# One transformer layer on one core: a prologue in another order, masks added inside the gate matmul, and half of the MLP's down projection placed in the first attention units

**Trace summary.** The page is one execution under the profiler, slowest core; times in us unless marked ns, Lnnn a source line. Parts: engine busy times, 40 slices in busy tenths (PEclk is TensorE's granted clock), DMA queues, the critical chain, the costliest instruction groups (busy, mean ns, idle before and its releaser), DMA issues.

```text
span 1268.9 us, 38958 instructions
## 1 busy us (share of the span) xinstructions
PE 1225.7 (97%) x15776; PEld 795.8 (63%) x15776; DVE 1182.7 (93%) x654; ACT 867.7 (68%) x1982; POOL 1140.2 (90%) x811
## 2 busy tenths in 40 slices
PE   4998899999999999999998999999999999999997
PEld 3456566666666666666665666666666666666665
DVE  4544899999999999999998999999999999999997
ACT  2524677777777677777775677777777777777774
POOL 3413999999999999999997999999999999999996
PEclk8898999999999999999998999999999999999999
DMA  2330011000011010100011010000001010000100
GB/s 77 71 93 14 15 37 35 35 27 26 35 45 64 24 40 35 35 30 25 34 46 54 29 44 35 29 24 35 35 35 67 27 45 35 32 29 27 35 28 18
DMA packets 32980, 47.76 MB, mean 38 GB/s; under 512 B 14368, under 2 KB 18592, under 8 KB 32928
## 3 DMA queue, kind: packets, MB, share of 16 engines
q1 hardware_dynamic: 32352, 45.95, 10.6%
q10 hardware_dynamic: 576, 1.06, 0.3%
HBM read 26.03 MB, written 4.19 MB: 24 GB/s over the span
## 4 chain that ended last, share of the span: by engine, by line
PE 74%; POOL 14%; issue 6%; DVE 3%; ACT 1%; DMA 1%; POOLq 0%; SPq 0%; DVEq 0%
PE context_bank L921 19%; PE scores L865 17%; PE normalizers L932 17%; PE scores L895 14%; POOL hid L448 10%; PE scores L847 2%; DVE mx L722 2%; PE scores L840 1%; POOL rr L433 1%; POOL newton L426 1%; POOL hid L453 1%; DMA x_sb<-x 1%; PE context_bank L829 1%; PE normalizers L829 1%; PE scores L792 1%
## 5 line engine op out<-in xcount | busy, mean ns | idle before, releaser
L448 POOL TENSOR_TENSOR hid<-ex 128x1024 f32<-128x1024 f32 x256 | 603.4, 2357 | 60.4 <-ACT ex L561 58.7
L722 DVE TENSOR_REDUCE mx<-scores 128x128 bf16<-128x2048 f32 x256 | 584.3, 2282 | 18.6 <-PE scores L865 18.6
L730 DVE TENSOR_TENSOR ex<-ex,normalizers 128x2048 f32<-128x2048 f32 x251 | 571.3, 2276 | 3.0 <-ACT normalizers L532 3.0
L921 PE MATMUL context_bank<-ex,v_st 128*32 128x128 f32 x8192 | 379.4, 283 | 1.7 <-DVE ex L738 1.7
L453 POOL TENSOR_TENSOR hid<-hid 128x512 f32<-128x512 f32 x256 | 327.1, 1278 | 20.1
L865 PE MATMUL scores<-q_st,k_st 72*128 72x128 bf16 x4096 | 327.4, 221 | 2.6 <-ACT ex L555 0.9
L865 PEld LDWEIGHTS scores<-q_st,k_st 72*128 72x128 bf16 x4096 | 232.6, 98 | 113.7 <-issue 90.8
L932 PE MATMUL normalizers<-hid,ident 128*128 128x128 f32 x2048 | 298.3, 289 | 3.7 <-POOL hid L453 2.6
L932 PEld LDWEIGHTS normalizers<-hid,ident 128*128 128x128 f32 x2048 | 249.8, 192 | 53.4 <-issue 48.6
L921 PEld LDWEIGHTS context_bank<-ex,v_st 128*32 128x32 f32 x8192 | 179.6, 109 | 163.2 <-issue 106.3
L895 PE MATMUL scores<-mx,neg_ident 128*128 128x512 bf16 x1024 | 266.9, 383 | 11.3 <-DVE mx L722 7.3
(11 more groups left out here) (116 smaller groups left out, 302.3 us busy)
## 6 DMA issues: line engine op xcount, KB each, us to landing
k_st<-k_parts SPq DMA_DIRECT2D x64, 288.0 KB
v_st<-v_pad SPq DMA_DIRECT2D x64, 256.0 KB, 2.4
q_st<-q_parts SPq DMA_DIRECT2D x48, 96.0 KB
k_parts<-ex SPq DMA_DIRECT2D x12, 128.0 KB, 2.2
q_parts<-ex SPq DMA_DIRECT2D x12, 128.0 KB, 2.2
x_sb<-x SPq DMA_DIRECT2D x4, 256.0 KB, 6.0
out<-hid SPq DMA_DIRECT2D x4, 256.0 KB, 2.6
w_sb<-w ACTq DMA_DIRECT2D x1, 640.0 KB, 7.6
```

Source lines behind the costliest of these rows:

```text
L448: pool.tensor_tensor(sum2[:, j % 2, :], e[:, 0:1024], e[:, 1024:2048], ALU.add).then_inc(s_pair, 1)
L722: dve.tensor_reduce(mx[:, par, :], all_heads(par), AX.X, ALU.max).then_inc(s_m, 1)
L730: dve.tensor_tensor(e, e, r, ALU.mult).then_inc(s_p, 1)
L921: ins = pe.matmul(ps_c[32 * jj:32 * jj + 32, P * s:P * s + P], v_st[:, (k // QS) % 2, h, :], ex[:, k % EBUF, P * h:P * h + P], start=False ...
```

**Starting point.**

| | before |
|---|---|
| median of 3 runs | 1272.82 us |
| profiled execution, its own time | 1270.69 us |
| span of its records | 1268.9 us |
| TensorE busy | 1225.7 us (97%) |
| VectorE busy | 1182.7 us (93%) |
| GpSimd busy | 1140.2 us (90%) |
| ScalarE busy | 867.7 us (68%) |
| granted TensorE clock, mean | 0.988 |

**Task.**

```python
xn = layernorm(x)                                   # 2048 x 128
Q, K, V = heads(xn @ Wq.T + bq), heads(xn @ Wk.T + bk), heads(xn @ Wv.T + bv)
attn = softmax(Q @ K.T / sqrt(8), axis=heads)       # 16 heads of 8
a = (attn @ V) @ Wo.T + bo
topw, topi = top_k(sigmoid(xn @ gate_w.T + lb_bias), 2)
topw = topw / (topw.sum(-1) + 1e-8)
for e in range(8):                                  # 64 hidden rows each
    m = topi == e
    wmean = (topw * m).sum() / max(m.sum(), 1)
    y = (silu(xn @ gate[e].T) * (xn @ up[e].T)) @ down[e].T
    out += where(m.any(-1), y * wmean, 0)
out += (silu(xn @ sg.T) * (xn @ su.T)) @ sd.T       # shared, 128 hidden rows
result = x + a + out
```

**Change tried.** The layer norm works in two halves of eight token tiles, and TensorE's projections of the first half stand ahead of the second half's transposes. The routing's means over tokens, the copy of the selection and the second bf16 parts stand between the first ten MLP tiles, which come in a new order: the shared tile of chunks 0 and 1 first, then their expert tiles, then chunks 2 and 3. The mask no longer has a bank of its own: a matmul of 8 rows with -2^40 adds it into the gate's bank ahead of Silu, for the experts that a token did not choose. The mean weight is multiplied into the down weights once, by ScalarE. The gate has three banks and the up projection three. The down projections of chunks 2 and 3 are cut into quarters of 128 tokens: one stands ahead of the first unit, seven inside units 0 to 6. VectorE zeroes half of `v_pad`; the MLP's weights load after the third part of x; two buffers of the loop lie in other tensors of the prologue.

```diff
+        QK_BANK = {(0, 0): 2, (0, 1): 3, (1, 0): 4, (1, 1): 5, (2, 0): 6, (2, 1): 2, (3, 0): 3, (3, 1): 4}
+        V_BANK = (5, 6, 0, 1)
+        LOGITS, SELT, SMALL = 7, 7, 6
+        GATE_BANK, UP_BANK = (2, 3, 0), (5, 4, 1)
+        DOWN_BANK = (7, 6, 7, 7)
+
+
+        SHARED = HT - 1
+        TILES = [(0, SHARED), (1, SHARED)] + [(c, p) for c in range(2) for p in range(SHARED)] + \
+                [(c, p) for c in range(2, 4) for p in range(HT)]
+
+
...
+        SUMS, MEANS, SPREAD, FOLD = 7, 7, 9, 9
...
-            pool.affine_select(out=sel_pat_bf[:, :].rearrange("e (b c) -> e b c", c=I),
-                               in_=sel_pat_bf[:, :].rearrange("e (b c) -> e b c", c=I),
-                               compare_op=ALU.not_equal, fill=1.0, base=0, pattern=[[-1, E], [0, I]],
-                               channel_multiplier=1).then_inc(s_const, 1)
+            pool.affine_select(out=far_pat[:, :, :], in_=far_pat[:, :, :], compare_op=ALU.not_equal,
+                               fill=-FAR, base=0, pattern=[[-1, E], [0, I]], channel_multiplier=1
+                               ).then_inc(s_const, 1)
...
+            std(0)
+            transposed(0)
+            transposed(1)
+            std(1)
+            act.preload_act_table_set("natural_log_exp_and_others")
+            act.wait_ge(s_wa, 32)
+            first_parts(0)
+            transposed(2)
+            transposed(3)
+            second_part(0)
+            second_part(1)
+            act.wait_ge(s_lb, 1)
+            act.activation(rt[:, 1], rt[:, 0], ACT.Exp, scale=-1.0).then_inc(s_le, 1)
+            for c in range(1, 4):
+                first_parts(c)
+            act.preload_act_table_set("silu_and_others")
+
...
+                if n == FOLD:
+                    act.wait_ge(s_wc, 1)
+                    act.wait_ge(s_wm, 32)
+                    for i in range(SHARED):
+                        act.mul(down_sb[:, i, :], down_sb[:, i, :], weight_of[:, i:i + 1]
+                                ).then_inc(s_fold, 1)
...
+            for half in range(2):
+                tiles = range(8 * half, 8 * half + 8)
+                h = slice(8 * half, 8 * half + 8)
+                for t in tiles:
+                    if t % 4 == 0:
+                        dve.wait_ge(s_x[t // 4], 16)
+                    note(dve.bn_stats(stats[:, t, :], x_sb[:, t, :]))
...
+            def hidden(n):
+
+                c, p = TILES[n]
                 if c >= 2:
                     dve.wait_ge(s_dn, c - 1)
-                for p in range(HT):
-                    n = HT * c + p
-                    dve.wait_ge(s_silu, n + 1)
-                    dve.wait_ge(s_um, n + 1)
-                    routed = p < HT - 1
-                    dst = gu[:, n % 2, :] if routed else hid[:, c % 2, p, :]
-                    ins = dve.tensor_tensor(dst, silu[:, n % 2, :], bank[2 + n % 2], ALU.mult)
-                    ins.then_inc(s_g2 if routed else s_h, 1)
-                    if routed:
-                        dve.wait_ge(s_g2, (HT - 1) * c + p + 1)
-                        dve.scalar_tensor_tensor(hid[:, c % 2, p, :], gu[:, n % 2, :],
-                                                 weight_of[:, p:p + 1], bank[4 + n % 2],
-                                                 ALU.mult, ALU.mult).then_inc(s_h, 1)
-                if c == 1:
+                dve.wait_ge(s_silu, n + 1)
+                dve.wait_ge(s_um, n + 1)
+                dve.tensor_tensor(hid_of(c, p), silu[:, n % 2, :], bank[UP_BANK[n % 3]], ALU.mult
+                                  ).then_inc(s_g2, 1)
+
+            def add_mlp(c, count):
+
+                dve.wait_ge(s_dn, count)
+                rows = x_sb[:, 4 * c:4 * c + 4, :].rearrange("p t d -> p (t d)")
+                dve.tensor_tensor(rows, rows, bank[DOWN_BANK[c]], ALU.add).then_inc(s_base, 1)
+
...
+                if isinstance(u, int) and u == 2:
+                    add_mlp(2, 3)
                 if exists(u - LAG):
                     probabilities(u - LAG, j - LAG)
+                if isinstance(u, int) and u == 6:
+                    add_mlp(3, 4)
...
+            transposes(0)
+            transposes(1)
+            pe.wait_ge(s_wa, 32)
+            project_qk(0)
+            logits(0)
+            logits(1)
+            project_v(0)
+            project_v(1)
+            transposes(2)
+            transposes(3)
+            logits(2)
+            logits(3).then_inc(s_lg, 1)
+            for c in range(1, 4):
+                project_qk(c)
+            project_v(2)
+            project_v(3)
+
...
+            def down_tile(c, t):
+
                 for p in range(HT):
-                    n = HT * c + p
-                    if n >= 2:
-                        pe.wait_ge(s_silu, n - 1)
-                    tok = xnT[:, 512 * c:512 * c + 512]
-                    pe.matmul(bank[n % 2], w_sb[:, C_G + P * p:C_G + P * p + P], tok,
-                              start=True, stop=True).then_inc(s_gate, 1)
-                    if n >= 2:
-                        pe.wait_ge(s_h, n - 1)
-                    if p < HT - 1:
-                        pe.matmul(bank[4 + n % 2], sel_pat_bf[:, P * p:P * p + P],
-                                  selT[:, 512 * c:512 * c + 512], start=True, stop=True)
-                    pe.matmul(bank[2 + n % 2], w_sb[:, C_U + P * p:C_U + P * p + P], tok,
-                              start=True, stop=True).then_inc(s_um, 1)
-                    if n == 0:
-
-                        pe.wait_ge(s_mw, 1)
-                        for i in range(HT - 1):
-                            ins = pe.matmul(bank[7][:, 8 + i:9 + i],
-                                            sel_pat[:, :, :].rearrange("e b c -> e (b c)")[:, P * i:P * i + P],
-                                            wm[:, 2:3], start=True, stop=True)
-                        ins.then_inc(s_wh, 1)
-                if c >= 1:
-                    down(c - 1)
-
+                    ins = pe.matmul(bank[DOWN_BANK[c]][:, P * t:P * t + P],
+                                    hid_of(c, p)[:, P * t:P * t + P], down_sb[:, p, :],
+                                    start=(p == 0), stop=(p == HT - 1))
+                if t == 3:
+                    ins.then_inc(s_dn, 1)
+
...
+                gate = pe.matmul(bank[GATE_BANK[n % 3]], w_sb[:, C_G + P * p:C_G + P * p + P], tok,
+                                 start=True, stop=(p == SHARED))
+                if p < SHARED:
+
+                    pe.wait_ge(s_selc, c + 1)
+                    gate = pe.matmul(bank[GATE_BANK[n % 3]],
+                                     far_pat[:, :, :].rearrange("e b c -> e (b c)")[:, P * p:P * p + P],
+                                     selT[:, 512 * c:512 * c + 512], start=False, stop=True)
+                gate.then_inc(s_gate, 1)
+                wait(pe, s_g2, n - 2)
+                pe.matmul(bank[UP_BANK[n % 3]], w_sb[:, C_U + P * p:C_U + P * p + P], tok,
+                          start=True, stop=True).then_inc(s_um, 1)
+                if n == 0:
+
+                    pe.wait_ge(s_sel, 1)
+                    for cc in range(4):
+                        for t in range(4):
+                            ins = pe.matmul(bank[SELT][32 * cc:32 * cc + E, P * t:P * t + P],
+                                            sel[:, 4 * cc + t, :], neg_ident[:, :],
+                                            start=True, stop=True)
+                    ins.then_inc(s_selT, 1)
...
+                if n + 1 == tiles_through(1):
+                    pe.wait_ge(s_fold, SHARED)
+                    pe.wait_ge(s_selc, 4)
+                    down_ready(0)
+                    for t in range(4):
+                        down_tile(0, t)
+                elif n + 1 == tiles_through(2):
+                    down_ready(1)
+                    for t in range(4):
+                        down_tile(1, t)
...
+            down_ready(2)
+            down_tile(2, 0)
+
+
+            def mlp_rest(u):
+
+                if u == 3:
+                    down_ready(3)
+                c, t = divmod(u + 1, 4)
+                down_tile(2 + c, t)
...
+                if isinstance(u, int) and u < CTX_LAG:
+                    mlp_rest(u)
```

More of the change, by code:

```diff
@@ L295, in _, with parts_out @@
                              ).then_inc(s_x[c], 16)
+            sp.wait_ge(s_x[2], 16)
+            sp.dma_start(w_sb[:, C_G:C_ALL], w_in[:, C_G:C_ALL]).then_inc(s_wm, 16)
             sp.dma_start(down_sb[:, :, :], down_in).then_inc(s_wm, 16)
-            for c in range(4):
+            def parts_out(c):
                 for parts, dram, s, n in ((k_parts, k_parts_dram, s_wk, 2 * c + 1),
@@ L306, in _ @@
                         ).then_inc(s[c], 16)
+            for c in range(4):
+                parts_out(c)
             def parts_of(dram, tile):
@@ L354, in store @@
                 sp.dma_start(dst, o_sb[:, :, :]).then_inc(s_out, 16)
-            for c in range(4):
+            sp.wait_ge(s_vs, 16)
+            sp.wait_ge(s_wk[0], 16 * PARTS)
```

(163 more changed lines are left out.)

160 lines of the change are left out of this document (77 added, 83 removed).

**Predicted.** VectorE sets the attention loop's pace, about 4.5 us per unit, untouched by the change, so only the prologue can move. Terms -13 + 3 - 7.4 + 2 = -15.4 us give 1257.4 us, range 1251 to 1263.

**After the run.** The edit saved 1.6% of the run time.

The changed kernel takes 1252.49 us (median of four runs, 1249.53 to 1255.94) where the kernel before takes 1272.81 us in the same comparison: a ratio of 0.9843, 95% interval 0.9817 to 0.9869, 20.3 us less. The profiled execution of the changed kernel took 1252.56 us, its span 1250.8 us.

A forecast was written before the change was run, and what follows sets the result against it.

The forecast's parts named there:

- Start of the tiles: Prologue before the first gate matmul: the first MLP tile starts near 29.5 us instead of 42.61, a gain of 13 us.
- normalising in halves: Prologue, layer norm ahead of TensorE's first work at 16.46 us: halves should start TensorE some 6 us earlier.
- evictions by ScalarE would hold the first tile: Prologue: with means and value evictions moved between tiles, ScalarE's evictions of Q and K hold the first tile, near 29.5 us.
- The tiles: 20 MLP tiles and two down chunks, 56.04 us before: selection transposes and a wait for folded mean weights add 3 us.
- From the tiles to the units: Tiles' end to first subtraction, 11.11 us before: seven of eight down quarters leave, about 3.7 us remains, gain 7.4 us.
- The units: First attention units: each quarter may run 0.2 us over, one addition falls where VectorE is full, plus 2 us.

**Why the prediction was right, with a gain too small by a quarter.**

**The cause.** The forecast was 1257.4 us, within 1251 to 1263; the kernel took 1252.49. The gain was made ahead of the attention units, where TensorE works in order. From 20.07 us to the last up projection, which ends at 85.81 us, it now stands 1.6 us in all for work of other engines, and seven of the eight quarters of the last two down projections have left the stretch behind it. The first MLP tile starts at 28.84 us, not 42.61 (13.8 us), and the end of the last up projection lies 3.3 us before the first subtraction of the maximum, not 11.1 (7.8 us). Putting the routing means back ahead of the first tile cost 9.3 us at that tile and 6.5 us of time (1258.97 us); putting back both the whole layer norm and the early load of the MLP's weights cost 6.5 us at the tile and 3.7 us of time (1256.23 us); putting the last two down projections back ahead of the units cost 6.2 us by unit 10 and 3.0 us of time (1255.53 us). By unit 10 (the maximum of the eleventh unit, after which all kernels run the same units) these three come to 22.7 us, against 20.4 that the change gained; they overlap a little. The marks are from one profile each. Of the three times only the first lies clear of the changed kernel's interval; the other two, four runs each, overlap it.

**Start of the tiles: forecast 13 us, measured 13.8.** The size was right, the shares were not, so that the close fit is in part luck. The prediction gave some 6 us to normalising in halves. With the layer norm whole again TensorE's first work came at 13.20 us, not at 16.46, and the kernel took 1251.07 us, no more than the changed one; its first tile came 2.8 us later. The later load of the MLP's weights, a line of the change that the prediction passed over, had by then brought the last x from 11.4 to 7.4 us. Only with both undone was the early start lost. The forecast that evictions by ScalarE would hold the first tile was wrong as well: the chain runs through TensorE's own work from 20.07 to 28.84 us without a gap.

**The tiles: forecast 3 us more, measured 0.9.** The new costs came, for the transposes of the selection and for folding the mean weights. TensorE waited 1.56 us for the fold of the mean weights into the down weights, and the down projection behind it took 6.36 us and not 4.46, at half clock: 3.5 us in all. What the sum lacked is the other side: the kernel before ran its first tiles at half clock too, after TensorE had stood 2.45 us for the routing sums. The timeline before has that wait:

```profile
42.36 0.24 PE L815 MATMUL context_bank<-ones_col,route_sums 128*8 128x1 f32 x4 [2.45 <-DVE route_sums L683]
```

With matmuls of no use put into its waits the same tiles took 52.87 us and not 56.04. So 3.2 us went away with the wait, and this is the term of the prediction that was mis-sized: it took 56.04 us as the price of the tiles and added 3, as if the clock were the same on both sides, though the profile before showed a granted clock of 0.50 there. Against 52.87 us the changed tiles cost 4.1 us more, 1.9 of it again half clock.

**From the tiles to the units: forecast 7.4 us less, measured 7.8.** Right. With the last two down projections whole again this stretch took 11.11 us, as before.

**The units: forecast 2 us more, measured 0.2.** The forecast cost came: the quarters run over by 0.1 to 0.4 us in units 2 to 6, and with the addition in unit 6 that is 1.7 us by unit 10. But the kernel before paid about as much there in other ways: its second unit ran at half clock, 5.13 us where 4.35 is the pace, and ahead of the maximum of unit 9 VectorE stood 0.49 us for scores, which it does in no kernel with the quarters. With the last two down projections whole again both came back. That the quarters hold the clock up is not shown, though: of the three kernels with neither quarters nor added matmuls, the one before with the mask in the gate took 4.35 us too.

**The clock as a term of its own.** The kernel before with such matmuls in its waits, and no work reordered, took 4.4 us less (1268.29 us, ratio 0.9956 to 0.9983). That this is close to the 5 us by which the forecast of 15.4 fell short of 20.3 is in part chance: by unit 10 that kernel had gained 2.3 us, and the changed kernel still has a half-clock stretch of its own. What the longest of the three stretches, 23.8 to 31.6 us, cost is not shown: with it gone the tiles began no earlier, but the fillers stood ahead of the routing that the tiles wait for. One profile hints that it is not free: where the same logits took 2.3 us longer, with the mask in the gate, the first tile came 1.8 us later than the late x explains.

TensorE: Matmul & The Clock Gate, a page of the Trainium skill, says in its section What's actually happening that the engine's default state is the throttled one and that activity lifts it. The filled waits agree: 1.00 in all three stretches, and 3.17 us less for the same tiles.

**What was worth nothing.** Adding the mask inside the gate's bank saves VectorE 16 operations of about 0.7 us, and by itself it left the time where it was (ratio 0.9976 to 1.0006). TensorE sets the pace of the tiles at 2.23 us and makes the same matmuls. That it frees two banks may have let gate and up have three each; this was not tried apart. The fold, too, was not tried apart.

**What stays open.** The marks at unit 10 and the times do not agree to better than about 4 us: the norm in one piece costs 1.1 us at unit 10 and nothing in the time, the whole downs 6.2 and 3.0. With the norm whole 1.6 us of that mark are the clock of one down projection, not the edit. The rest of the difference arises later, in code that is the same for all. From the maximum of unit 10 to the last maximum passed 1090.9 us before, 1093.2 after and 1088.1 to 1091.9 in the six experiments; of the 3.8 us between the changed kernel and the one with the whole norm, 2.9 lie before unit 136, most of it at units 128 to 130, where the program passes from one loop to the next, TensorE stands for 3.44 us in the changed kernel and 2.91 in the other, and the granted clock from 660 to 670 us is 0.55 and 0.72. What sets the length of that stretch was not tried.

**What to carry to other kernels.**

Where one engine works in order through a prologue, ask at each of its waits which later work does not need what it waits for, and put that first; work that fits into idle stretches of the first loop iterations can be nearly free there (here 0.2 us net for seven quarters). Price a wait of TensorE with the half-clock stretch that may follow it, and read the granted clock of a stretch before you carry its time into a forecast. Two parts of a change that both bring the same event forward are not to be added up: undo them one at a time and together.

**What the runs showed of the hardware that was not expected.**

The same wait of TensorE is not always followed by half clock, 1.2 of 2.4 GHz. Before the first down projection five kernels show the same idle time, and the 40 matmuls then take 6.36 us in three of them (the changed one; the one with the means ahead of the first tile; the one with norm whole and weights early) and 4.73 in two (the one with the norm whole; the one with the last downs whole). Timelines of TensorE, the changed kernel and then the one with the norm whole:

```profile
53.70 6.36 PE L908 MATMUL context_bank<-down_sb,hid 128*128 128x128 f32 x40 [1.56 <-ACT down_sb L576]
```

```profile
56.41 4.73 PE L907 MATMUL context_bank<-down_sb,hid 128*128 128x128 f32 x40 [1.56 <-ACT down_sb L575]
```

This is 1.6 us by which two profiles differ; no cause in the code was found, and whether another execution of the same kernel would show the same was not tried. The second unit does the same. After an equal wait its four matmuls ran at half clock in the changed kernel with the last downs whole (granted clock 0.50 from 100 to 102 us) and at full clock in the kernel before with the mask in the gate (1.00):

```profile
99.93 1.89 PE L1009 MATMUL scores<-mx,neg_ident 128*128 128x512 bf16 x4 [1.25 <-DVE mx L799]
```

```profile
118.50 1.04 PE L896 MATMUL scores<-mx,neg_ident 128*128 128x512 bf16 x4 [1.25 <-DVE mx L722]
```

A stretch that is full by the record can also lose the clock: in the kernel before it fell within the 32 matmuls of the logits, which leave no gap (TensorE busy 2.00 of 2.00 us from 22 to 24 and from 24 to 26 us, granted clock 0.97 and then 0.50).

VectorE's operations on two tensors of SBUF slow down beside GpSimd. A product of 128x128 took 0.29 us in the kernel before, when GpSimd was at rest, and 1.19 us with the means ahead of the first tile, when GpSimd was subtracting. The operations of one input in the same chain did not slow: a reciprocal took 0.25 us and a sum over tokens 0.38 in both. The timeline before:

```profile
40.66 0.29 DVE L677 TENSOR_TENSOR rt<-rt,rs 128x128 f32<-128x128 f32 x1
```

The page SBUF — State Buffer of the Trainium skill says in its section Who interferes with whom that a VectorE instruction with two SBUF inputs contends with a GpSimd instruction that reads SBUF, and that the port pair they share is an exclusive lock. The trace agrees: 1.19 us is about the length of one such subtraction (1.15 us). In the changed kernel the same chain stands between tiles, and from the first tile (28.84 us) to the last step of that chain its chain of waits runs through TensorE's own work.
